# DMA transposes in place of TensorE transposes for the ternary weights of a gated cross-attention and BitLinear block on eight cores

## The chip, the cores and the metric

The kernel runs on the 8 cores of one Trainium2 chip. Each core computes one batch element, and all weights go to every core. The metric is the device time of the slowest core, in microseconds (us). Engines are named as the profile names them: PE is TensorE (PEld its weight loads), DVE is VectorE, ACT is ScalarE, POOL is GpSimd, and SP is the queue from which nearly all DMAs are issued.

## The reference

Per batch element x is [224, 512] and the context is [750, 384], all float32.

```
n   = layernorm(x)
q, k, v = n @ Wq, ctx @ Wk, ctx @ Wv            # 16 heads of 64
x   = x + tanh(g_xattn) * (softmax(q k^T / 8) v @ Wo + bo)
n   = layernorm(x)
# w_fc [2048, 512] and w_proj [512, 2048] are made ternary per row:
#   scale = clip(mean |row|, 1e-5);  tern = clip(round(row / scale), -1, 1)
h   = n @ (tern_fc * scale_fc)^T + gate * (n @ v^T @ fast_b^T @ u^T)     # rank 16
r   = relu(h)^2
x   = x + tanh(g_ffn) * (r @ (tern_proj * scale_proj)^T)
```

The change touches how the two ternary matrices are made and turned round, since PE needs them with the summed dimension on the partitions.

## The kernel before, in words

Everything is written by hand: for each engine there is a list of steps in `ORDER` (lines 113 to 176), and each engine works through its list strictly in that order, with semaphore waits inside each step. A step on PE can carry the PSUM bank that it fills, as `K.2.0@7`. The steps that matter here:

- `V`, `X`, `Q`, `K` (PE): values, transposed x, queries and keys. `Q.p` and `K.p.h` are for a pair of heads. ACT writes the high half (lines 594 and 601), DVE the low half (lines 778 and 786), and SP copies part of it to other partitions (`Q` and `K` in the sync list, lines 507 to 515).
- Per head `i` of 16: `M.i.t` scores for the row maximum (PE line 1006, DVE reduction line 800), `R.i` (the maximum spread and handed on by ACT, line 613), `S.i.b` scores (PE lines 1032 and 1033, exponential on ACT, line 657, two PSUM banks in turn), `A.i.b` weighted values (PE line 1050), `N.i` (ACT copies the sums out, lines 667 and 668), `inv` and `mul` (normalisation on DVE and POOL).
- `P.s.c`: output projection of token tile `s` (two tiles of 112 tokens); `resid.s` and `renorm.s` (DVE: residual, statistics, layer norm); `turn.s` (PE transposes the tile); `turned.s` (ACT high half, DVE low half); `slow`, `F` (first ternary product, PE line 929), `lowrank` with `zget` and `zcut` on DVE (the rank 16 branch); `relu`, `square` on ACT, `high` on DVE, `low` on POOL; `Y` (second ternary product, PE line 1145) and `out`.
- Ternary rows: eight groups `g`, four of w_fc (512 rows each, as 128 partitions by 4 by 512) and four of w_proj (128 rows of 2048). Each group is a tile of 128 by 2048. `rows.g` loads it (SP, ring of three buffers `rows32`), `sum.g` sums |w| on ACT (lines 637 and 641), `rowscale.g` makes the scale (DVE), `tern.g` multiplies by 1/scale and adds the constant ROUND = 1.5 * 2^23, which rounds to an integer (POOL, line 439), `round.g` takes ROUND off again, caps at 1 and writes float16 `tern` (DVE, line 821, one buffer), `T.g.k` (k = 0, 1) turns eight blocks of 128 by 128 on PE into a PSUM bank (line 1060), and DVE copies the bank out with the cap at -1 (line 840) to `fc_t` (groups 0 to 3) or `proj_t` (4 to 7). So there are 16 `T` steps with 128 transposes on PE and 16 copies on DVE.

`slow` and `F` need groups 0 to 3, `Y` needs groups 4 to 7. `T.0.0` stands among the query and key steps of PE's list, and `T.7.1` between the steps of `P.1`.

Of the kernel before, what the change touches and what calls it, by code (L numbers as in the profile page):

```python
# [105 lines left out]
def normalise_rows(eng, x, work, y_bits, out, s):  # L106
# [8 lines left out]
        ctx.0 wv.0.0 ctx.1 wv.1.0 ctx.2 wv.2.0 x.0 wk.0 wk.1 wk.2 wv.0.1 wv.1.1 wv.2.1 wq.0 wq.1 wq.2 bo.0 wq.3  # L115
        rows.1 rows.0 u.0 rows.2 Q.0 rows.3 Q.7 Q.5 K.2.0 K.0.0 Q.3 K.0.1 Q.2 K.2.1 K.1.1 Q.1 Q.6 K.1.0 wo.0
        rows.4 Q.4 K.3.1 K.3.0 rows.5 K.4.0 rows.6 K.4.1 K.5.1 K.5.0 rows.7 K.6.1 K.7.0 K.6.0 K.7.1 out.0 out.1
        out.2
    """,
    "gpsimd": """  # L120
        norm.0 residual.0 tern.0 tern.1 tern.2 tern.3 umake.0 tern.4 mul.0 mul.1 tern.5 tern.6 mul.2 mul.3
        tern.7 mul.4 mul.5 mul.6 low.0 low.1 low.2 low.3 low.4 low.5 low.6 low.7 low.8 low.9 low.10 low.11
# [6 lines left out]
        cut.fb.0 N.1 S.2.0 sum.4 S.2.1 K.3.0 R.3 S.2.2 S.3.0 S.3.1 S.3.2 R.4 K.4.0 N.2 S.4.0 S.4.1 N.3 sum.5
        S.4.2 K.4.1 R.5 N.4 S.5.0 S.5.1 K.5.1 S.5.2 R.6 sum.6 K.5.0 N.5 S.6.0 S.6.1 S.6.2 R.7 N.6 S.7.0 sum.7  # L130
        S.7.1 S.7.2 K.6.1 R.8 N.7 S.8.0 S.8.1 S.8.2 R.9 N.8 S.9.0 S.9.1 S.9.2 K.7.0 K.6.0 K.7.1 R.10 S.10.0 R.11
        N.9 S.10.1 S.10.2 R.12 S.11.0 S.11.1 S.11.2 N.10 S.12.0 R.13 S.12.1 S.12.2 N.11 S.13.0 S.13.1 R.14
        S.13.2 N.12 S.14.0 S.14.1 R.15 N.13 S.14.2 S.15.0 S.15.1 N.14 S.15.2 N.15 turned.0 relu.2 relu.1 relu.0
# [6 lines left out]
        bo.0 cut.wk.0 cut.ctx.2 V.3 cut.ctx.0 cut.wk.2 cut.wk.1 V.5 amax.wq V.11 V.1 V.9 rowscale.0 cut.ctx.1  # L140
        G.wq score.0 round.0 Q.0 K.0.1 rowscale.1 Q.5 Q.7 K.0.0 Q.3 V.7 T.0.0 K.2.0 rowscale.2 M.0.0 Q.2 K.2.1
        M.0.1 rowscale.3 ubound.0 K.1.1 T.0.1 M.1.0 Q.6 FB.0 M.1.1 K.1.0 Q.4 G.z M.2.0 round.1 peak.fb.0 Q.1
        amax.fb U.0 M.2.1 G.fb M.3.0 K.3.1 cut.fb.0 M.3.1 T.1.0 rowscale.4 U.1 M.4.0 K.3.0 T.1.1 M.4.1 round.2
        M.5.0 G.bound K.4.0 M.5.1 inv.0 T.2.1 round.3 M.6.0 T.2.0 inv.1 M.6.1 K.4.1 rowscale.5 M.7.0 T.3.0 K.5.1
        T.3.1 round.4 K.5.0 M.7.1 round.5 T.4.1 M.8.0 rowscale.6 T.4.0 inv.2 T.5.1 M.8.1 round.6 M.9.0 K.6.1
        M.9.1 inv.3 rowscale.7 T.6.0 pscale.0 M.10.0 T.5.0 M.10.1 K.7.0 M.11.0 K.6.0 M.11.1 K.7.1 M.12.0 PB.0
        M.12.1 inv.4 M.13.0 M.13.1 M.14.0 M.14.1 inv.5 M.15.0 M.15.1 inv.6 T.6.1 round.7 inv.7 mul.7 resid.0
        renorm.0 T.7.0 T.7.1 turned.0 zget.0 zcut.0 resid.1 renorm.1 high.0 high.1 high.2 turned.1 high.3 high.4
        high.5 high.6 zget.1 zcut.1 high.7 high.8 high.9 high.10 high.11 high.12 high.13 high.14 high.15 out.0
# [17 lines left out]
        S.14.1 A.13.0 R.15@5 P.0.0 P.0.1 A.13.1 A.13.2 S.14.2 S.15.0 T.6.1@5 A.14.0 S.15.1 A.14.1 A.14.2 S.15.2
        P.0.2 A.15.0 A.15.1 A.15.2 P.0.3 P.0.4 P.0.5 P.0.6 P.0.7 P.1.0 P.1.1 T.7.0@5 P.1.2 T.7.1@6 P.1.3 P.1.4
        turn.0 P.1.5 P.1.6 slow.3.0 lowrank.0 slow.1.0 slow.0.0 slow.2.0 P.1.7 F.2.0 F.2.1 F.1.0 F.1.1 F.0.0
        F.0.1 F.7.0 F.4.0 F.6.0 F.5.0 F.5.1 F.7.1 F.4.1 F.3.0 F.3.1 turn.1 F.6.1 Y.0.0 Y.0.1 Y.0.2 Y.0.3 Y.0.4  # L170
        lowrank.1 Y.0.5 Y.0.6 Y.0.7 Y.0.8 Y.0.9 Y.0.10 F.9.0 F.9.1 Y.0.11 F.11.0 F.12.0 F.10.0 F.10.1 F.8.0
# [1015 lines left out]
```

## Time and profile before

| | us |
|---|---|
| three runs | 214.24, 217.05, 236.67; median 217.05 |
| the profiled execution | 217.72 |
| its span, from the first to the last instruction, slowest core (core 6) | 215.8 |
| spans of the eight cores | 208.7 to 215.8 |

Rows below are from core 6 of the profiled execution; times in a row count from the start of its span. Its time is 1.9 us over the span. "Busy" of PE counts from the start of a matmul to its modelled end, and successive matmuls overlap, so the spacing in the chain of waits, not the mean duration, says what one matmul costs the engine.

### The profile page before, as it was taken

How to read it: one execution, taken by the hardware profiler on the slowest of the kernel's cores; microseconds unless marked ns; L12 is line 12 of the kernel's file. 1: busy time of each engine (PE TensorE's matmuls, PEld its weight loads, DVE VectorE, ACT ScalarE, POOL GpSimd, SP SyncE). 2: the span in 40 equal slices, each digit the busy share in tenths (PEclk: the TensorE clock that was granted, in tenths of full speed). 3: DMA queues.
4: the chain of work that ended last, by engine and by line, in shares of the span. 5: the costliest groups of instructions: out<-in, count | busy, mean ns of one | idle time of the engine just before them, and what ended most of it. 6: DMA issues, size and time to landing. Idle time of an engine off the chain costs nothing.

```text
span 215.8 us, 4077 instructions; the slowest of 8 cores (208.7 to 215.8 us)
## 1 busy us (share of the span) xinstructions
PE 203.9 (95%) x1436; PEld 153.0 (71%) x1436; DVE 147.1 (68%) x298; ACT 116.5 (54%) x268; POOL 53.0 (25%) x73
## 2 busy tenths in 40 slices
PE   5299999999989999899999999999999999999993
PEld 5234444486657987689779888789878646878983
DVE  0115907998999888699979989894516366872353
ACT  0110545998985756756877865557546101571810
POOL 7600202523448700301130404000101000071440
PEclk9859999999999999999999999999999999999999
DMA  1599999601811288024615100100000000000001
...
DMA packets 12323, 20.48 MB, mean 95 GB/s; under 512 B 3408, under 2 KB 6192, under 8 KB 11792
## 3 DMA queue, kind: packets, MB, share of 16 engines
...
## 4 chain that ended last, share of the span: by engine, by line
PE 56%; ACT 1%; DVE 0%; issue 0%
PE ps L1050 15%; PE ps L1145 7%; PE ps L1079 7%; PE ps L929 6%; PE ps L991 5%; PE ps L1006 4%; PE ps L1032 4%; PE ps L1033 4%; PE ps L1060 3%; PE ps L1012 1%; PE ps L1127 1%; PE ps L1100 1%; PE ps L1071 0%; ACT keys_a L607 0%; PE ps L1087 0%; PE ps L335 0%
## 5 line engine op out<-in xcount | busy, mean ns | idle before, releaser
L1050 PE MATMUL ps<-e_room,vals 125*128 125x224 f32 x192 | 43.5, 359 | 0.7 <-ACT e_room L657 0.7
L972 PE MATMUL ps<-proj_t,e_room 128*125 128x512 f32 x72 | 35.0, 634 | 4.1 <-DMA proj_t<-in_wv 4.1
L800 DVE TENSOR_REDUCE row_max<-ps 112x1 bf16<-112x750 f32 x32 | 29.9, 935 | 9.4 <-PE ps L1006 9.2
L1050 PEld LDWEIGHTS ps<-e_room,vals 125*128 125x128 f32 x192 | 34.1, 190 | 3.0 <-ACT e_room L657 1.0
L657 ACT ACTIVATE e_room<-ps,score_scale 125x448 f32<-125x448 f32 x48 | 29.0, 628 | 12.3 <-issue 6.3
L439 POOL TENSOR_SCALAR rows<-rows,fc_inv 128x512 f32<-128x512 f32 (+1 forms) x20 | 19.3, 980 | 41.5 <-DVE fc_inv L813 41.5
L972 PEld LDWEIGHTS ps<-proj_t,e_room 128*125 128x125 f32 x72 | 14.0, 202 | 19.5 <-issue 19.5
L991 PE MATMUL ps<-ctx_s,wk_s 128*128 128x375 f16 x144 | 25.3, 323 | 0.0
L1032 PE MATMUL ps<-q_a,keys_a 128*125 128x224 f16 x96 | 21.2, 260 | 0.0
L1033 PE MATMUL ps<-q_b,keys_b 96*125 96x224 f16 x96 | 21.2, 260 | 0.0
L991 PEld LDWEIGHTS ps<-ctx_s,wk_s 128*128 128x128 f16 x144 | 14.0, 98 | 8.5 <-issue 0.3
L607 ACT ACTIVATE keys_a<-ps 64x375 f16<-64x375 f32 x32 | 15.3, 478 | 6.9 <-PE ps L991 5.3
L804 DVE RECIPROCAL den<-den 128x224 f32<-128x224 f32 x8 | 12.4, 1544 | 9.1 <-ACT early L668 9.1
...
L572 POOL TENSOR_TENSOR vals<-ctx_s,vals 128x224 f16<-128x224 f32 x16 | 9.8, 639 | 32.8 <-DVE vals L906 32.8
L569 POOL TENSOR_TENSOR early<-early,den 128x224 f32<-128x224 f32 x7 | 4.6, 659 | 52.6 <-DVE den L804 52.6
L1006 PE MATMUL ps<-keys_a,q_a 128*112 128x375 f16 x64 | 15.8, 327 | 0.9 <-DVE fc_t L840 0.5
L677 ACT ACTIVATE vals<-ps,relu_scale 128x112 f32<-128x112 f32 x32 | 8.9, 359 | 11.8 <-PE ps L1127 9.6
L1079 PE MATMUL ps<-stage,early 128*112 128x512 f32 x32 | 15.1, 599 | 0.0
L929 PEld LDWEIGHTS ps<-ctx_s,fc_t 128*128 128x128 f16 x256 | 14.2, 98 | 1.0 <-DVE ctx_s L885 0.4
L929 PE MATMUL ps<-ctx_s,fc_t 128*128 128x112 f16 x256 | 14.9, 213 | 0.0
L1145 PE MATMUL ps<-proj_t,vals 128*112 128x256 f16 (+1 forms) x96 | 14.7, 308 | 0.1
...
## 6 DMA issues: line engine op xcount, KB each, us to landing
...
proj_t<-in_wv SPq DMA_DIRECT2D x6, 256.0 KB, 12.2
fc_t<-in_wk SPq DMA_DIRECT2D x3, 512.0 KB, 12.0
keys_b<-keys_a SPq DMA_DIRECT2D x16, 93.8 KB, 2.3
e_room<-in_ctx_t SPq DMA_DIRECT2D x3, 375.0 KB, 10.1
```

Source lines behind the costliest of these rows:

```text
L439: last = eng.tensor_scalar(part, part, inv, ROUND, ALU.mult, ALU.add)
L657: a.activation(e32[:, i % 2, b, :], ps[0:KT, S_BANK + (SBANKS * i + b) % S_RING, 0:2 * NQ], ACT.Exp, scale=score_scale[0:KT, :]).then_inc( ...
L800: v.tensor_reduce(row_max[:, i % 2, t:t + 1], ps[0:SUB, M_BANK:M_BANK + 2, 0:KH], AX.XY, ALU.max).then_inc(done, 1)
L929: mm(hidden(n, k), fc_t[:, d, j * P:(j + 1) * P], xT[:, half, d, tile(n // UNITS)], start=(half == 0 and d == 0), stop=False)
L972: last = mm(ps[0:KT, bank_of["V", i, 0], :], ctx32[:, d * NK + c * KT:d * NK + (c + 1) * KT], wv32[:, d * INNER + half * D:d * INNER + (ha ...
L991: last = mm(bank[:, 0:KH], wk_s[:, wh, d, i * P:(i + 1) * P], ctx_s[:, xh, d, step[2] * KH:(step[2] + 1) * KH], start=(k == 0), stop=(k == ...
L1006: last = mm(ps[0:SUB, M_BANK + half, 0:KH], q_a[:, i, t * SUB:(t + 1) * SUB], keys_a[:, slot, i % 2, half * KH:(half + 1) * KH], start=Tru ...
L1032: mm(dst, keys_a[:, slot, i % 2, keys], q_a[:, i, :], start=True, stop=False)
L1033: last = mm(dst, keys_b[:, slot, i % 2, keys], q_b[:, i, :], start=False, stop=True)
L1050: last = mm(ps[:, A_BANK, 0:NQ], vals[0:KT, c * PAIRS * 3 * DH + cols.start: c * PAIRS * 3 * DH + cols.stop], e32[:, i % 2, b, k * NQ:(k + ...
L1079: last = mm(ps[0:SUB, P_BANK + i, :], o_t[:, c, tile(i)], wo32[:, c, :], start=(c == 0), stop=(c == ICH - 1))
L1145: last = mm(ps[0:SUB, place, cols], r_s[:, j, half, tile(s)], proj_t[:, j, cols], start=(j == 0 and half == 0), stop=(j == HCH - 1 and hal ...
```

## The change

1. `tern.g` (POOL) multiplies by 1/scale and caps at -1 from below. `round.g` (DVE) caps at 1 from above and adds ROUND, in place and in float32. A new step `trim.g` takes ROUND off and writes float16 `tern`, now two buffers: groups 0 to 2 on POOL, groups 3 to 7 on ACT.
2. The PE steps `T.g.k` and their copies on DVE are gone. `T.g` in the sync list is one DMA transpose of the whole 128 by 2048 tile into `fc_t` or `proj_t`. SP issues it only when `trim.g` is done and the transpose before it has landed.
3. `trim.g` waits for the transpose of group g-2 (its buffer), and `rows.g` for `trim.(g-3)`.
4. `fc_t` is laid out by blocks; `fb32` and `fb_sq` live in its last quarter, so `T.3` also waits for `G.z` and `cut.fb`. `diag` lives in `waste`.
5. All five lists are written anew; apart from `T`, `round` and `trim` the steps in them are the same, in another order. Places that the prediction speaks of:

```
sync:   ... rows.0 rows.2 rows.1 u.0 K.0.0 Q.6 Q.0 K.0.1 K.1.1 rows.3 K.2.1 T.0 Q.1 Q.2 rows.4 T.1 K.1.0 Q.7 Q.4
        wo.0 Q.5 K.2.0 rows.5 T.2 Q.3 K.3.0 K.3.1 rows.6 K.4.1 T.3 K.4.0 T.4 rows.7 T.5 K.5.0 K.5.1 T.6 K.6.0
        K.6.1 T.7 K.7.1 K.7.0 out.0 out.2 out.1
gpsimd: norm.0 residual.0 tern.0 trim.0 tern.1 trim.1 tern.2 umake.0 trim.2 tern.3 tern.4 mul.0 tern.5 mul.1 ...
scalar: ... S.0.0 S.0.1 sum.4 Q.5 R.1 S.0.2 ... K.3.1 trim.3 R.3 ... sum.5 ... sum.6 ... S.4.2 trim.4 S.5.1 S.5.0 N.4 trim.5
        ... R.7 sum.7 S.7.0 N.6 trim.6 R.8 ... S.8.2 R.9 trim.7 R.10 ... N.15 turned.0 turned.1 relu.1 ...
vector: ... G.bound M.5.0 cut.fb.0 round.5 ... mul.7 resid.0 renorm.0 resid.1 turned.0 renorm.1 zget.0 zcut.0 turned.1
        zget.1 zcut.1 high.0 ...
tensor: ... P.0.6 P.0.7 P.1.2 P.1.3 P.1.4 P.1.5 P.1.6 P.1.7 turn.0 slow.0.0 slow.2.0 lowrank.0 slow.1.0 slow.3.0 turn.1
        F.1.0 F.1.1 ...
```

The list of PE before had, at the last place: `P.0.7 P.1.0 P.1.1 T.7.0 P.1.2 T.7.1 P.1.3 P.1.4 turn.0 P.1.5 P.1.6 slow.3.0 lowrank.0 slow.1.0 slow.0.0 slow.2.0 P.1.7 F.2.0`, and DVE `mul.7 resid.0 renorm.0 T.7.0 T.7.1 turned.0 zget.0 zcut.0 resid.1 renorm.1`.

```diff
-                last = eng.tensor_scalar(part, part, inv, ROUND, ALU.mult, ALU.add)
+                last = eng.tensor_scalar(part, part, inv, -1.0, ALU.mult, ALU.max)
...
+        def wait_for_tern(eng, group):
+
+            eng.wait_ge(*made[engine_of("round", group)])
+            if group >= TERN_RING:
+                eng.wait_ge(*turned_rows(group - TERN_RING))
...
-                        sp.wait_ge(*made[engine_of("round", i - ROWS_RING)])
+                        sp.wait_ge(*made[engine_of("trim", i - ROWS_RING)])
...
+                elif kind == "T":
+
+                    sp.wait_ge(*made[engine_of("trim", i)])
+                    if i >= 1:
+                        sp.wait_ge(*turned_rows(i - 1))
+                    if i < G_FC:
...
+                        if i == G_FC - 1:
+                            sp.wait_ge(*made["tensor", "G", "z"])
+                            sp.wait_ge(*made[engine_of_low("fb", 0)])
+                        dst = fc_t[:, 4 * i:4 * i + 4, :, :].rearrange("p j c n -> p (j c) n")
+                    else:
...
+                        dst = proj_t[:, :, (i - G_FC) * P:(i - G_FC + 1) * P]
+                    sp.dma_start_transpose(dst, tern[:, i % TERN_RING, :]).then_inc(s_turned[i % TERN_RING], 16)
...
+                elif kind == "trim":
+                    wait_for_tern(pool, i)
+                    g.tensor_scalar(tern[:, i % TERN_RING, :], rows32[:, i % ROWS_RING, :], -ROUND, 1.0, ALU.add,
+                                    ALU.mult).then_inc(done, 1)
...
+                elif kind == "trim":
+                    wait_for_tern(act, i)
+                    a.activation(tern[:, i % TERN_RING, :], rows32[:, i % ROWS_RING, :], ACT.Copy,
+                                 bias=-ROUND).then_inc(done, 1)
...
-                    v.tensor_scalar(tern[:], rows32[:, i % ROWS_RING, :], -ROUND, 1.0, ALU.add,
-                                    ALU.min).then_inc(done, 1)
...
+                    v.tensor_scalar(rows32[:, i % ROWS_RING, :], rows32[:, i % ROWS_RING, :], 1.0, ROUND, ALU.min,
+                                    ALU.add).then_inc(done, 1)
...
-                elif kind == "T":
-                    g, k = i, step[2]
-                    pe.wait_ge(*made["vector", "round", g])
-                    for m in range(8):
...
-                            for group in range(G_FC):
-                                for half in range(2):
-                                    pe.wait_ge(*made["vector", "T", group, half])
+                            for group in range(G_FC - TERN_RING, G_FC):
+                                pe.wait_ge(*turned_rows(group))
```

## Rows read from the trace of the kernel before

**Rows 1.** The page's first part: busy time and share of the span by engine.

```profile
PE 203.9 (95%) x1436; PEld 153.0 (71%) x1436; DVE 147.1 (68%) x298; ACT 116.5 (54%) x268; POOL 53.0 (25%) x73
```

**Rows 2.** The chain that ended last, in order of time: start us, us, what.

```profile
by line: PE ps L1050 14.7%; PE ps L1145 6.6%; PE ps L1079 6.5%; PE ps L929 5.8%; PE ps L991 5.3%; PE ps L1006 3.8%; PE ps L1032 3.7%; PE ps L1033 3.5%; PE ps L1060 2.8%; PE ps L1012 1.1%; PE ps L1127 0.7%; PE ps L1100 0.5%; PE ps L1071 0.4%
...
96.63 0.45 PE ps L1060 x8
...
179.77 1.72 PE ps L1079 x4
...
181.88 0.59 PE ps L1100 x12
182.47 1.18 PE ps L929 x24
```

**Rows 3.** Busy time by stretch: length, then PE, PEld, DVE, ACT, POOL.

```profile
43.60:71.90 28.30, 27.30 (x159) 20.77 (x158) 26.42 (x64) 23.27 (x60) 14.72 (x23) 1.00 0.25 69
73.40:129.70 56.30, 55.40 (x432) 46.49 (x430) 49.66 (x88) 39.09 (x74) 9.38 (x11) 1.00 0.39 126
...
173.96:184.40 10.44, 10.44 (x82) 6.04 (x81) 7.48 (x23) 0.54 (x1) 0.00 (x0) 1.00 0.00 1
```

**Rows 4.** The same of line 1060 alone (PE, PEld).

```profile
43.60:71.90 28.30, 1.22 (x16) 1.06 (x16) 1.00 0.25 69
...
91.15:129.70 38.55, 5.79 (x80) 5.06 (x80) 1.00 0.31 98
```

**Rows 5.** Groups by line and shape: count, busy us, mean ns of one.

```profile
L821 DVE TENSOR_SCALAR tern<-rows 128x2048 f16<-128x2048 f32 x8 | 10.0, 1255 | 0.4 <-POOL rows L439 0.4
...
L1060 PE MATMUL ps<-ident,tern 128*128 128x128 f16 x128 | 9.4, 219 | 0.2 <-ACT q_b L613 0.2
...
L439 POOL TENSOR_SCALAR rows<-rows,fc_inv 128x2048 f32<-128x2048 f32 x4 | 7.9, 1972 | 25.7 <-DVE fc_inv L813 25.7
L641 ACT ACTIVATE waste<-rows 128x2048 f16<-128x2048 f32 x4 | 7.6, 1909 | 1.9 <-DMA rows<-in_w_proj 1.9
...
L840 DVE TENSOR_SCALAR fc_t<-ps 128x1024 f16<-128x1024 f16 x8 | 5.4, 679 | 0.8 <-PE ps L1060 0.7
```

**Rows 6.** Timelines of ACT and PE around `sum.4`: start us, us, instruction, idle before.

```profile
87.34 1.91 ACT L641 ACTIVATE waste<-rows 128x2048 f16<-128x2048 f32 x1 [1.87 <-DMA rows<-in_w_proj]
...
89.92 1.02 PE L1050 MATMUL ps<-e_room,vals 125*128 125x224 f32 x4 [0.69 <-ACT e_room L657]
```

**Rows 7.** Timeline between the output projection and the first ternary product.

```profile
174.22 0.75 DVE L876 SCALAR_TENSOR_TENSOR e_room<-ps,tanh_g,xt 112x512 f32<-112x512 f32 x1 [1.64 <-PE ps L1079]
...
175.01 0.69 DVE L878 BATCH_NORM_STATS2 stats<-e_room 112x6 f32<-112x512 f32 x1
...
178.43 0.55 DVE L107 TENSOR_SCALAR e_room<-e_room,work,y_bits 112x512 f32<-112x512 f32 x1
...
179.22 0.55 PE L1087 MATMUL ps<-ident,e_room 112*128 112x112 f32 x4
...
179.81 0.54 ACT L671 ACTIVATE ctx_s<-ps 128x448 f16<-128x448 f32 x1 [9.24 <-PE ps L1087]
180.38 0.62 DVE L885 SCALAR_TENSOR_TENSOR ctx_s<-ps,ctx_s 128x448 f16<-128x448 f32 x1 [0.22 <-ACT ctx_s L671]
...
182.51 0.33 DVE L889 TENSOR_SCALAR keys_a<-ps,z_scale 128x112 f32<-128x112 f32 x1 [1.50 <-PE ps L1100]
...
183.87 0.34 DVE L896 SCALAR_TENSOR_TENSOR keys_a<-keys_a,masks 128x112 bf16<-128x112 bf16 x1
```

**Rows 8.** DMA issues: operands, count, KB each, median us from issue to landing.

```profile
keys_b<-keys_a SPq DMA_DIRECT2D x16, 93.8 KB, 2.3
...
q_a<-q_a SPq DMA_DIRECT2D x8, 56.0 KB, 2.2
```

**Rows 9.** Timelines of DVE (`round.0`, `M.5.0`) and ACT (`N.4`), for due times.

```profile
50.48 1.23 DVE L821 TENSOR_SCALAR tern<-rows 128x2048 f16<-128x2048 f32 x1 [0.44 <-POOL rows L439]
...
94.93 0.93 DVE L800 TENSOR_REDUCE row_max<-ps 112x1 bf16<-112x750 f32 x1
...
106.15 0.35 ACT L668 ACTIVATE early<-ps 64x224 f32<-64x224 f32 x1
```

More of the change, by code:

```diff
@@ L114 @@
     "sync": """
[L115 to L118, printed above, removed]
+        ctx.0 wv.0.0 ctx.1 wv.1.0 ctx.2 wv.2.0 x.0 wk.0 wk.1 wk.2 wv.0.1 wv.1.1 wv.2.1 wq.0 wq.1 wq.2 wq.3 bo.0
+        rows.0 rows.2 rows.1 u.0 K.0.0 Q.6 Q.0 K.0.1 K.1.1 rows.3 K.2.1 T.0 Q.1 Q.2 rows.4 T.1 K.1.0 Q.7 Q.4
@@ L119 @@
+        wo.0 Q.5 K.2.0 rows.5 T.2 Q.3 K.3.0 K.3.1 rows.6 K.4.1 T.3 K.4.0 T.4 rows.7 T.5 K.5.0 K.5.1 T.6 K.6.0
+        K.6.1 T.7 K.7.1 K.7.0 out.0 out.2 out.1
     """,
     "gpsimd": """
-        norm.0 residual.0 tern.0 tern.1 tern.2 tern.3 umake.0 tern.4 mul.0 mul.1 tern.5 tern.6 mul.2 mul.3
-        tern.7 mul.4 mul.5 mul.6 low.0 low.1 low.2 low.3 low.4 low.5 low.6 low.7 low.8 low.9 low.10 low.11
-        low.12 low.13 low.14 low.15
+        norm.0 residual.0 tern.0 trim.0 tern.1 trim.1 tern.2 umake.0 trim.2 tern.3 tern.4 mul.0 tern.5 mul.1
@@ L124 @@
+        tern.6 mul.2 tern.7 mul.3 mul.4 mul.5 mul.6 low.0 low.1 low.2 low.3 low.4 low.5 low.6 low.7 low.8 low.9
+        low.10 low.11 low.12 low.13 low.14 low.15
     """,
     "scalar": """
-        tanh.0 peak.ctx.2 V.0 V.2 peak.wk.1 V.10 V.6 V.8 peak.wq.1 cut.wk.0 cut.ctx.2 X.3 cut.wk.2 cut.ctx.0
-        cut.wk.1 X.1 peak.wq.3 X.2 X.0 sum.0 cut.ctx.1 sum.1 Q.0 K.0.1 Q.5 K.0.0 Q.7 K.2.0 Q.3 sum.2 Q.2 K.2.1
-        sum.3 V.4 K.1.1 Q.1 Q.6 K.1.0 R.0 fbsq.0 Q.4 R.1 S.0.0 S.0.1 S.0.2 S.1.0 S.1.1 N.0 S.1.2 K.3.1 R.2
@@ L129 @@
[L129 to L133, printed above, removed]
@@ L140 @@
[L140 to L144, printed above, removed]
@@ L145 @@
[L145 to L149, printed above, removed]
@@ L150 @@
-        out.1 out.2
+        peak.ctx.0 peak.ctx.1 amax.ctx copies.0 peak.wk.0 norm.0 peak.wk.2 amax.wk peak.wq.0 G.ctx_wk V.7
+        peak.wq.2 cut.wk.2 cut.ctx.0 cut.ctx.1 bo.0 cut.wk.0 amax.wq V.5 cut.ctx.2 cut.wk.1 G.wq score.0
+        rowscale.0 Q.6 Q.0 V.11 K.0.0 round.0 V.1 rowscale.1 K.0.1 K.1.1 K.2.1 V.9 M.0.0 round.1 Q.2 Q.1 M.0.1
+        V.3 rowscale.2 M.1.0 rowscale.3 Q.3 ubound.0 K.1.0 M.1.1 Q.7 Q.4 M.2.0 round.2 Q.5 M.2.1 K.2.0 M.3.0
+        rowscale.4 U.0 FB.0 peak.fb.0 amax.fb M.3.1 K.3.0 round.3 M.4.0 K.3.1 G.z U.1 M.4.1 G.fb inv.0
@@ new lines @@
+        rowscale.5 G.bound M.5.0 cut.fb.0 round.5 M.5.1 round.4 M.6.0 inv.1 M.6.1 K.4.0 K.4.1 M.7.0 rowscale.6
+        K.5.0 M.7.1 K.5.1 M.8.0 inv.2 M.8.1 round.6 M.9.0 rowscale.7 pscale.0 M.9.1 round.7 M.10.0 K.6.0 K.6.1
+        M.10.1 inv.3 M.11.0 M.11.1 K.7.1 M.12.0 K.7.0 M.12.1 M.13.0 inv.4 M.13.1 M.14.0 PB.0 M.14.1 M.15.0 inv.5
+        M.15.1 inv.6 inv.7 mul.7 resid.0 renorm.0 resid.1 turned.0 renorm.1 zget.0 zcut.0 turned.1 zget.1 zcut.1
+        high.0 high.1 high.2 high.3 high.4 high.5 high.6 high.7 high.8 high.9 high.10 high.11 high.12 out.0
@@ L167 @@
[L167 to L171, printed above, removed]
@@ L354, in flamingo_core @@
         s_rows = [sem(f"rows_in{n}") for n in range(ROWS_RING)]
+        s_turned = [sem(f"rows_turned{n}") for n in range(TERN_RING)]
         s_keys = [sem(f"keys_in{n}") for n in range(KEY_RING)]
@@ L1138, in _ @@
                             pe.wait_ge(*made["vector", "zget", 1])
-                        for group in range(G_FC, GROUPS):
-                            for half in range(2):
-                                pe.wait_ge(*made["vector", "T", group, half])
+                        for group in range(GROUPS - TERN_RING, GROUPS):
+                            pe.wait_ge(*turned_rows(group))
                     if j % UNIT == 0:
```

110 lines of the change are left out of this document (56 added, 54 removed).

## The prediction, made before any run of the change

> **What bounds the kernel now.** I read the page's busy shares first: PE is busy for 95% of the span, DVE 68%, ACT 54%, POOL 25% [rows 1]. A busy PE may still wait, so next comes the chain that ended last. It is PE, piece after piece, from 91.15 us to the end; line 1060, the turning of the ternary rows, holds 2.8% of the span in it, 6.0 us, and a whole step of eight transposes costs 0.45 us there, though one transpose lasts 219 ns from issue to end [rows 2, 5]. So from 91 us on, PE work taken out is time taken out. Before that the stretches by engine show another picture: between 43.6 and 71.9 us DVE is busy for 26.42 of 28.30 us, and PE waits for keys and row maxima in turn [rows 3]. There a PE step taken out gives little by itself. The rows of line 1060 by stretch say where the 16 steps lie: two (16 transposes) in the DVE stage, ten (80) between 91.15 and 129.70 us [rows 4]; of the other four, one lies at about 86 us, one late in the attention and two among the last projection steps.
>
> **The change part by part.** The sum is made against the profiled execution: 217.7 us, of which 215.8 are its span; that is 0.7 us above the median of the three runs, 217.05.
>
> 1. PE's transposes go: 16 x 0.45 = 7.2 us of PE work [rows 2]. Fourteen of the steps lie where PE sets the pace and count in full. The two in the DVE stage count only as far as DVE gets faster. It loses two copies of 0.68 us there [rows 5], but the keys and queries before the first scores keep their length and the rewritten list puts two value copies and `round.1` ahead of them. I take 0.4 of 0.9 us, so 0.5 us is lost (0 to 0.9).
>
> 2. DVE's sixteen copies of 0.68 us go, 10.8 us [rows 5]. Beyond 91 us DVE is not on the chain, so this counts for nothing there except safety. `round` stays with eight runs. Its new form writes float32 in place and is not in the trace. The nearest row is `round` itself, 1.26 us [rows 5]; the other end is the two-operand form of 448 columns at 0.62 us [rows 7], which would make 2.8 us of 2048 columns and add 12.6 us to DVE, about what the copies give back. I take 1.26, the same operation on the same tile.
>
> 3. `trim` on POOL, three of about 1.97 us by the row of `tern` with the same tile [rows 5]. POOL is busy for a quarter of the span [rows 1]; its own next steps cover this. Behind `trim.2`, which waits for the landing of `T.0`, stand `tern.3`, `tern.4` and `mul.0`.
>
> 4. `trim` on ACT, five of about 1.91 us by the row of `sum.4` to `sum.7`, which pass the same tile through ACT [rows 5]: 9.55 us, all between heads 1 and 9. In before's times that is from 73.4 to 129.7 us, where ACT is busy for 39.09 of 56.30 us [rows 3]. With 48.6 us of work in a stage that loses eleven PE steps (5.0 us) and the stall of part 5, ACT would be busy for 96% of it. That is the price if the cover fails (rival B). I cost it at nothing, because each trim stands where PE has other work: after `trim.6`, for example, PE still has a key step, a weighted step and `M.9.1` between `S.7.1` and the scores that need the next exponential. `sum.5` to `sum.7` are blocks of the same length, and only `sum.4` shows a PE wait behind it.
>
> 5. That wait goes. `sum.4` sits 1.87 us waiting for its rows, ACT's exponentials queue behind it, and PE stands for 0.69 us [rows 6]. In the new sync list `rows.4` follows `Q.2`, ahead of `K.1.0`, `wo.0` and four query copies that it used to follow. 0.7 us saved.
>
> 6. The DMA transposes, eight of 512 KB from SBUF to SBUF. No row shows one. The shortest landing between SBUF places is 2.2 us, for 56 KB; at that row's rate 512 KB takes 20.1 us, at the rate of the 93.8 KB row 12.6 us, and the step between the two rows (0.1 us for 37.8 KB) makes 3.4 us [rows 8]. I keep 2.2 and 20.1 as ends and take 3.4, from the two rows that differ in size alone. The value hardly matters while it is short. Waits added on SP: `T.0` stands ahead of `Q.1` and `Q.2`, `T.1` (behind the landing of `T.0`) ahead of `K.1.0`, `Q.7`, `Q.4` and `wo.0`, `T.3` (behind `cut.fb`) ahead of `K.4.0` and `T.4`, `T.5` ahead of both halves of `K.5`. Those are wanted one to five heads later. The tightest new wait is `trim.5` on ACT, which needs `T.3` landed: `cut.fb` follows `M.5.0`, which ends at 95.9 us, and `trim.5` follows `N.4`, which ends at 106.5 us [rows 9]. So 10.6 us are free. Behind `trim.5` are the exponentials, and PE waits for those.
>
> 7. The stage between projection and F loses its cover, and this is the step that I think matters. `T.7` and two projection steps filled it; now the list puts all of `P.1` ahead of `turn.0` and nothing beside the chain that follows. Counted from the start of `resid.0`: resid and statistics take 1.5 us (174.22 to 175.70), the layer norm 3.3 us (to 178.98) [rows 7]. The six remaining `P.1` steps at 0.86 us each (four records of line 1079 are two steps, 1.72 us [rows 2]) end at 4.9. `turn.0` ends at about 5.35. DVE does `resid.1` first (5.15 to 6.65), then the low half of `turned.0`, 0.62 us, to 7.25; PE starts `slow` at 7.45 and has stood for 2.1 us. Four slow steps of 0.39 and `lowrank.0` of 0.59 [rows 2] take it to 9.6, but `turn.1` waits for `renorm.1`, 3.3 us on DVE behind `turned.0`, to 10.7: 1.1 us. Then `zget.0` and `zcut.0`, 1.7 us (182.51 to 184.21 [rows 7]), come behind `renorm.1` and hold `F.1.0` to 12.4, while PE has only `turn.1`: 1.3 us. Together 4.5 us; now the same stretch shows PE busy for 10.44 of 10.44 us [rows 3]. Busy hides some tenths of overlap, so I take 4.0 (0 to 4.5; nothing if the two tiles overlap better than I count).
>
> Sum: -7.2 + 0.5 - 0.7 + 4.0 = -3.4, so 214.3 us for this execution, and 213.7 us off the median.
>
> A rule against this change. The transposes on PE cost 56 ns each in the chain (0.45 us by eight [rows 2]). The Trainium skill, page "VectorE: DVE Perf Modes", section "The three transpose paths", gives 390 ns for a 128 by 128 transpose on TensorE and 1309 ns through the DMA crossbar, and prefers TensorE where PSUM will do. The trace is far below the first figure; no run here shows the second. If the sixteen blocks of a tile went one by one, an estimate from that page is 20.9 us a tile, which is rival C. By another figure of the Trainium skill, 261 GB/s in "DMA: Bandwidth & Descriptors", section "Latency and other measured facts", the estimate is 2.0 us, and rival C is void.
>
> **The rivals.** A, the full gain: the stage of part 7 stays covered, or the idle time moves to where DVE used to be late. Then -7.2 - 0.7 = -7.9 at best, 209 to 210 us. For it: PE is the chain for 121 us, and DVE, which was 93% busy early [rows 3], is lighter by 10.8 us. Against it: the lists, counted above, show a chain of three DVE steps with no PE work beside it.
>
> B, ACT becomes the bound between heads 1 and 9. The highest share that ACT holds over a long stretch now is 23.27 of 28.30, 82% [rows 3]; at a share of 90%, 48.6 us of work take 54.0 us against the 50.6 that I assume: +3.4, 217 to 218 us. Against it: the sums of the same length pass now.
>
> C, the slower one: a transpose moves its tile block by block. At the 56 KB row's rate, 20.1 us, eight in a row from the end of `trim.0` (50.48 + 1.23 + 1.97 = 53.7 us [rows 5, 9]) land at 214.5 us, and all of `Y` (6.6% of the span in the chain, 14.2 us [rows 2]) comes after: at least 231 us. It decides before that: past 10.6 us each, `trim.5` waits for `T.3` and then `trim.7` for `T.5`, some 2 us for each further microsecond, so the kernel is over 2% slower from about 14.5 us a transpose. At 12.6 us it costs 4 us and the forecast becomes 218. For it: nothing shows such a DMA. Against it: the 0.1 us between 56 and 94 KB says that length is cheap.
>
> **How the numbers follow.** Forecast (212 to 216 us) 0.40; A 0.35; B 0.12; C 0.13. A measurement of this kernel can tell about 2% from no change, 4.3 us here. The forecast lies inside that, with a tail of 0.05 on the fast side; A is beyond it; B lies inside but for 0.03; C is beyond it on the other side. Faster 0.40, same 0.44, slower 0.16. The range takes in A but for its lower end and the unknown prices of parts 2, 4 and 6 up to a transpose of about 14 us: 207.5 to 221 us. For the likeliest case alone it is 212 to 216.
>
> **What would show it.** Right: line 1060 gone and the chain still PE; waits of PE of 1 to 2 us each before `slow.0.0`, `turn.1` and `F.1.0`; no wait of ACT on a DMA at a trim; `sum.4` without its wait; transposes landing in 2 to 10 us. Wrong: PE waits for exponentials between heads 1 and 9 (B); ACT's trims or PE's `Y` waiting for a transpose (C); PE unbroken between projection and F (A).

## The result, and the profile after

The changed kernel takes 248.0 us (median of four; 246.58 to 248.2), 1.150 times the kernel before (95% interval 1.143 to 1.156): 15% slower, where the prediction said 213.7. The profiled execution took 248.2 us with a span of 246.5 us on core 3; the other cores lie between 237.8 and 244.8. In some executions the cores of one die show a lower granted clock than the others and the time is some per cent longer; all times from here on are of the other executions, so a2_slow_fc below has none and hl1_both one, and the profiles of h1_held and hl1_both are read on cores that kept the higher clock.

First the busy times of the changed kernel and, below them, its TensorE in 40 equal slices of the span with the granted clock in tenths.

```profile
PE 206.8 (84%) x1308; PEld 152.8 (62%) x1308; DVE 153.7 (62%) x282; ACT 125.4 (51%) x273; POOL 99.8 (41%) x76
...
PE   6199999996779679059799974999999996799994
...
PEclk9769999997999979759999996899999999989999
```

Against [rows 1], PE's instructions went from 1436 to 1308, as the change intends, but its share fell from 95% to 84%, because the span is 31 us longer; its busy time rose from 203.9 to 206.8 us. DVE was to lose 10.8 us of copies and went from 147.1 to 153.7. POOL went from 53.0 to 99.8 us. Three `trim` of 1.90 us explain 5.7 of these 46.8. The chain that ended last, between 45 and 110 us, by line, says who sets the pace there:

```profile
by line: POOL rows L441 47.3%; issue 16.1%; POOL proj_t L453 4.6%; DVE rows L858 3.8%; DVE row_max L839 2.9%; POOL tern L591 2.9%; DVE q_b L820 2.6%; DVE vals L468 2.2%; DVE fc_scale L851 2.2%; POOL rden L446 2.0%; DVE wk_s L800 1.8%; DVE k
```

Line 441 is `divide_rows`, the helper of `tern`: nearly half of this chain. The chain of the kernel before is followed back to about 89 us only; there it is PE, and POOL has no entry [rows 2]. The groups by line and shape (count, busy us, mean ns of one, idle before and its releaser):

```profile
L441 POOL TENSOR_SCALAR rows<-rows,fc_inv 128x512 f32<-128x512 f32 x16 | 31.6, 1992 | 6.2 <-DVE fc_inv L852 6.2
L441 POOL TENSOR_SCALAR rows<-rows,fc_inv 128x2048 f32<-128x2048 f32 x4 | 28.6, 7158 | 6.1 <-DVE fc_inv L852 6.1
L858 DVE TENSOR_SCALAR rows<-rows 128x2048 f32<-128x2048 f32 x8 | 17.6, 2201 | 9.3 <-POOL rows L441 9.3
L680 ACT ACTIVATE tern<-rows 128x2048 f16<-128x2048 f32 x5 | 9.5, 1903 | 9.2 <-DVE rows L858 9.2
L591 POOL TENSOR_SCALAR tern<-rows 128x2048 f16<-128x2048 f32 x3 | 5.7, 1897 | 2.7 <-DVE rows L858 2.7
```

The reader is to compare the second line with [rows 5]: same line of code, same tile, same engine, 7158 ns against 1972. Only the second operation of the instruction and its constant changed, from `add` to `max`. Both forms of `trim` cost about what was forecast, 1.90 us for 1.97 and 1.91. `round` (L858) has a mean of 2201 ns and waits 9.3 us for POOL. Its eight runs are not alike. Here is the worst one, in the timelines of DVE, POOL and PE (start us, us, instruction, idle before):

```profile
94.06 1.11 DVE L829 SCALAR_TENSOR_TENSOR keys_a<-ps,keys_a 64x375 f16<-64x375 f32 x2
97.20 8.17 DVE L858 TENSOR_SCALAR rows<-rows 128x2048 f32<-128x2048 f32 x1 [2.03 <-POOL rows L441]
105.41 0.94 DVE L839 TENSOR_REDUCE row_max<-ps 112x1 bf16<-112x750 f32 x1
...
89.26 15.04 POOL L441 TENSOR_SCALAR rows<-rows,fc_inv 128x512 f32<-128x512 f32 x5
...
98.25 0.92 PE L1071 MATMUL ps<-e_room,vals 125*128 125x224 f32 x4
107.55 1.04 PE L1079 MATMUL ps<-ident_b,proj_t 128*128 128x128 bf16 x8 [8.37 <-DVE keys_a L829]
```

Two things happen one after the other. DVE stands 2.03 us until `tern.3` is done, and then its own `round.3`, 1.22 us elsewhere, takes 8.17 us: POOL is in the long `tern.4`, which ends at 104.3 us, 1.1 us before `round.3`. The row maximum, the keys and PE (8.37 us) stand behind it, since DVE works its list in order. At 143 us the same happens to the four small `diag` instructions beside `tern.7`: 7.43 us together.

PE loses more than its idle time. In the stretch 95 to 125 us of the changed kernel its busy time and clock are (length; PE, PEld, DVE, ACT, POOL; clock, DMA share, GB/s):

```profile
95.00:125.00 30.00, 19.57 (x123) 16.54 (x122) 26.20 (x36) 16.46 (x28) 17.09 (x5) 0.83 0.27 66
```

The granted clock has a mean of 0.83 there, where before it was 1.00 [rows 3]. It fell while PE stood for those 8.37 us, to a mean of 0.66. From 107.5 to 112.0 us PE is busy for 4.46 of 4.50 us at a clock of 0.50, which is 1.2 GHz, the lower of its two levels; from 112.0 to 118.0 us the mean is back at 0.99.

At the end stage the timeline of PE shows the three holes that the prediction counted:

```profile
209.57 0.96 PE L950 MATMUL ps<-ctx_s,fc_t 128*128 128x112 f16 x16 [2.03 <-DVE ctx_s L906]
212.60 0.60 PE L1101 MATMUL ps<-ident,e_room 112*128 112x112 f32 x4 [0.70 <-DVE e_room L108]
214.21 0.22 PE L1140 MATMUL ps<-keys_a,u_t 128*128 128x112 bf16 x1 [1.00 <-DVE keys_a L917]
```

And the DMA issues show the transposes landing in 7.1 and 4.9 us (median of four each):

```profile
fc_t<-tern SPq DMA_TRANSPOSE x4, 7.1
proj_t<-tern SPq DMA_TRANSPOSE x4, 4.9
```

### The profile page after: what moved, and what is told of

The parts are those of the page before. It is cut to its first block, busy times and chain, and to the rows that moved or that the text cites. A ratio compares the mean times of both kernels' runs of the same rounds, so it can differ in the third digit from the quotient of the medians.

```text
span 246.5 us, 3776 instructions; the slowest of 8 cores (237.8 to 246.5 us)
## 1 busy us (share of the span) xinstructions
PE 206.8 (84%) x1308; PEld 152.8 (62%) x1308; DVE 153.7 (62%) x282; ACT 125.4 (51%) x273; POOL 99.8 (41%) x76
## 4 chain that ended last, share of the span: by engine, by line
PE 54%; DVE 19%; POOL 16%; issue 5%; DMA 4%; SPq 0%; DVEq 0%; POOLq 0%
POOL rows L441 12%; PE ps L993 12%; PE ps L1071 11%; PE ps L1093 6%; PE ps L1157 6%; PE ps L950 5%; DMA proj_t<-in_wv 4%; DVE row_max L839 3%; PE ps L1027 3%; DVE waste L887 3%; PE ps L1053 3%; PE ps L1054 3%; PE ps L1012 2%; DVE rows L858 2%; DVE g_inv L763 2%
## 5 line engine op out<-in xcount | busy, mean ns | idle before, releaser
L441 POOL TENSOR_SCALAR rows<-rows,fc_inv 128x512 f32<-128x512 f32 (+1 forms) x20 | 60.2, 3025 | 12.3 <-DVE fc_inv L852 12.3
L839 DVE TENSOR_REDUCE row_max<-ps 112x1 bf16<-112x750 f32 x32 | 32.3, 1008 | 15.3 <-PE ps L1027 14.9
L1071 PEld LDWEIGHTS ps<-e_room,vals 125*128 125x128 f32 x192 | 35.8, 197 | 1.8 <-ACT early L707 0.7
L1012 PE MATMUL ps<-ctx_s,wk_s 128*128 128x375 f16 x144 | 26.3, 331 | 0.2 <-issue 0.2
L858 DVE TENSOR_SCALAR rows<-rows 128x2048 f32<-128x2048 f32 x8 | 17.6, 2201 | 9.3 <-POOL rows L441 9.3
L1053 PE MATMUL ps<-q_a,keys_a 128*125 128x224 f16 x96 | 22.8, 276 | 0.0
L1054 PE MATMUL ps<-q_b,keys_b 96*125 96x224 f16 x96 | 22.6, 274 | 0.0
L1002 PE MATMUL ps<-early,stage 128*128 128x224 f32 x64 | 15.3, 387 | 5.0 <-DVE vals L468 2.4
L950 PE MATMUL ps<-ctx_s,fc_t 128*128 128x112 f16 x256 | 16.4, 219 | 2.0 <-DVE ctx_s L906 2.0
L1002 PEld LDWEIGHTS ps<-early,stage 128*128 128x128 f32 x64 | 12.7, 207 | 7.8 <-DVE vals L468 3.2
L950 PEld LDWEIGHTS ps<-ctx_s,fc_t 128*128 128x128 f16 x256 | 15.1, 102 | 3.4 <-DVE ctx_s L906 2.2
## 6 DMA issues: line engine op xcount, KB each, us to landing
stage<-in_wo SPq DMA_DIRECT2D x1, 2048.0 KB, 10.8
```

Of the source, the lines that this page charges most:

```text
L441: last = eng.tensor_scalar(part, part, inv, -1.0, ALU.mult, ALU.max)
L839: v.tensor_reduce(row_max[:, i % 2, t:t + 1], ps[0:SUB, M_BANK:M_BANK + 2, 0:KH], AX.XY, ALU.max).then_inc(done, 1)
L858: v.tensor_scalar(rows32[:, i % ROWS_RING, :], rows32[:, i % ROWS_RING, :], 1.0, ROUND, ALU.min, ALU.add).then_inc(done, 1)
L950: mm(hidden(n, k), fc_t[:, j, d, :], xT[:, half, d, tile(n // UNITS)], start=(half == 0 and d == 0), stop=False)
L1002: last = mm(bank[:, 0:NQ], stage[:, d * INNER + i * P:d * INNER + (i + 1) * P], xT32[:, d, :], start=(d == 0), stop=(d == DCH - 1))
L1012: last = mm(bank[:, 0:KH], wk_s[:, wh, d, i * P:(i + 1) * P], ctx_s[:, xh, d, step[2] * KH:(step[2] + 1) * KH], start=(k == 0), stop=(k == ...
```

## The experiments

Five causes could lie behind the loss. T1: GpSimd's `tern` with `max` is the slow instruction, and what waits for it. T2: the DMA transposes. T3: the holes at the end. T4: the trims on ScalarE. T5: the new lists themselves. Ratios are to the kernel before, with their 95% intervals. Code is shortened: `rows32[g]`, `tern[ring]` and `tern[:]` stand for the tile of the group, and signals and most waits are left out.

**e1_pool_adds.** The changed kernel, POOL back to its old operation pair, the cap at -1 moved into `round`:

```
-  eng.tensor_scalar(part, part, inv, -1.0, ALU.mult, ALU.max)            # POOL, tern
+  eng.tensor_scalar(part, part, inv, ROUND, ALU.mult, ALU.add)
-  v.tensor_scalar(rows32[g], rows32[g], 1.0, ROUND, ALU.min, ALU.add)    # DVE, round
+  v.tensor_scalar(rows32[g], rows32[g], ROUND + 1.0, ROUND - 1.0, ALU.min, ALU.max)
```

> The changed kernel with the two capping steps moved between engines: GpSimd's tern is (mult inverse, add rounding constant) as before the change, and VectorE's round caps the rounded number on both sides in place, (min constant+1, max constant-1); trims, transposes by DMA and all orders stay. Same result. T1 (GpSimd's max is what is slow): GpSimd's rows go back to about 0.73 us for 512 columns and 1.97 for 2048, its busy time from 99.8 to about 59 us, no round stays above 2 us, and the kernel takes 213 to 220 us. T2 (the DMA transposes), T4 (the trims on ScalarE) and T5 (the new orders by themselves) leave what they cost in: 235 us or more if one of them is the main cause.

212.6 to 215.6 us in six runs, ratio 0.990 (0.983 to 0.996). Its busy times and groups:

```profile
PE 198.2 (94%) x1308; PEld 147.7 (70%) x1308; DVE 138.3 (65%) x282; ACT 125.1 (59%) x273; POOL 59.0 (28%) x76
```
```profile
L441 POOL TENSOR_SCALAR rows<-rows,fc_inv 128x2048 f32<-128x2048 f32 x4 | 7.9, 1978 | 6.7 <-DVE fc_inv L852 6.7
L858 DVE TENSOR_SCALAR rows<-rows 128x2048 f32<-128x2048 f32 x8 | 9.8, 1219 | 0.1
```

Same shape, 1978 ns; `round` 1219 ns with no wait. Two instructions' operations are all that separates 248 from 214 us, and VectorE's is not the slow one: its old pair takes 1.21 to 1.23 us in the changed kernel wherever nothing holds it. T2 to T5 cannot be the main cause, since all of them are still in. The spans say where the 34.7 us between the two profiled executions lie: PE idle 246.5 - 206.8 = 39.7 us in the changed kernel and 211.8 - 198.2 = 13.6 in this one, 26.1 us; and PE busy 8.6 us longer for the same 1308 instructions. In the stretch of the changed kernel shown above this kernel has

```profile
95.00:125.00 30.00, 29.65 (x195) 24.46 (x194) 27.55 (x40) 27.09 (x47) 5.29 (x4) 1.00 0.64 125
```

**e2_before_pool_max.** The kernel before, with that one operation; the rounding constant is left out on both engines, so the weights are cut but not rounded:

```
-  last = eng.tensor_scalar(part, part, inv, ROUND, ALU.mult, ALU.add)
+  last = eng.tensor_scalar(part, part, inv, -1.0, ALU.mult, ALU.max)
-  v.tensor_scalar(tern[:], rows32[g], -ROUND, 1.0, ALU.add, ALU.min)
+  v.tensor_scalar(tern[:], rows32[g], 0.0, 1.0, ALU.add, ALU.min)
```

> The kernel before with GpSimd's tern alone changed to (mult inverse, max -1), as the changed kernel has it; the rounding constant is left out on both engines, so the weights of the feed-forward part are cut but not rounded. No other edit. T1: GpSimd's rows take 1.99 us for 512 columns (16 of them) and 7.16 for 2048 (4), some 41 us more on GpSimd, VectorE's rounds wait, and the time rises by 10 to 30 us, to 227 to 247. If the order of the operations on GpSimd does not matter (T2 to T5), within 2% of 217.

244.9 and 245.6 us, ratio 1.134 (1.121 to 1.147): most of the loss, 29 us, without the lists, trims or transposes of the change.

```profile
L439 POOL TENSOR_SCALAR rows<-rows,fc_inv 128x2048 f32<-128x2048 f32 x4 | 28.6, 7152 | 19.4 <-DVE fc_inv L813 19.4
```
```profile
L821 DVE TENSOR_SCALAR tern<-rows 128x2048 f16<-128x2048 f32 x8 | 17.1, 2141 | 9.8 <-POOL rows L439 9.8
```

**m1_forms.** The disputed cost by itself, appended behind e1_pool_adds: eight operation pairs on POOL, a round of DVE instructions beside each.

> e1_pool_adds with a measurement appended behind the end: on a free 128x2048 tile of 4 bytes GpSimd runs, one at a time, (mult, add), (mult, max), (mult, min), (add, mult), (min, max), max alone, (min, add), (mult, add); beside each VectorE runs twice a one-input 128x2048 pass in place, a 128x224 copy from PSUM and a 128x512 product of two SBUF tiles. T1: (mult, add) and (add, mult) take 1.9 to 2.0 us, every form with max or min 5 to 8 us. If VectorE is held, its instructions beside a slow form take up to the length of that form; the appended part adds 45 to 70 us. If the length on GpSimd comes from something else in the kernel (the tile, the neighbours), all forms take the same.

The timeline of POOL, in the order of that list (the first line is (mult, add)):

```profile
208.80 3.19 POOL L616 TENSOR_SCALAR rows<-rows 128x2048 f32<-128x2048 f32 x1 [2.91 <-DVEq L946]
215.12 8.18 POOL L616 TENSOR_SCALAR rows<-rows 128x2048 f32<-128x2048 f32 x1 [3.12 <-DVEq L954]
225.70 7.08 POOL L616 TENSOR_SCALAR rows<-rows 128x2048 f32<-128x2048 f32 x1 [2.40 <-DVEq L954]
237.59 1.90 POOL L616 TENSOR_SCALAR rows<-rows 128x2048 f32<-128x2048 f32 x1 [4.81 <-DVEq L954]
244.30 1.89 POOL L616 TENSOR_SCALAR rows<-rows 128x2048 f32<-128x2048 f32 x1 [4.81 <-DVEq L954]
251.01 5.37 POOL L616 TENSOR_SCALAR rows<-rows 128x2048 f32<-128x2048 f32 x1 [4.82 <-DVEq L954]
261.19 7.09 POOL L616 TENSOR_SCALAR rows<-rows 128x2048 f32<-128x2048 f32 x1 [4.81 <-DVEq L954]
273.09 1.90 POOL L616 TENSOR_SCALAR rows<-rows 128x2048 f32<-128x2048 f32 x1 [4.81 <-DVEq L954]
```

One arithmetic operation with one `max` or `min` takes 7.1 us (8.18 where DVE's pass ran beside its start), `max` alone 5.37; (mult, add) and (add, mult) take 1.90 (3.19 in the first line, where again DVE's pass ran beside it). The expectation was wrong for (min, max): 1.89 us. So `max` is not slow in every form: beside `min` it is fast, while with an arithmetic operation or alone it is slow. DVE beside them (L950 the one-input pass, L951 the copy from PSUM, L952 the product of two SBUF tiles):

```profile
215.12 1.23 DVE L950 TENSOR_SCALAR rows<-rows 128x2048 f32<-128x2048 f32 x1 [0.18 <-DVE rows L952]
216.38 0.39 DVE L951 COPY rows<-ps 128x224 f32<-128x224 f32 x1
216.80 4.45 DVE L952 TENSOR_TENSOR rows<-rows 128x512 f32<-128x512 f32 x1
221.29 3.09 DVE L950 TENSOR_SCALAR rows<-rows 128x2048 f32<-128x2048 f32 x1
224.41 0.39 DVE L951 COPY rows<-ps 128x224 f32<-128x224 f32 x1
224.84 0.69 DVE L952 TENSOR_TENSOR rows<-rows 128x512 f32<-128x512 f32 x1
225.71 8.15 DVE L950 TENSOR_SCALAR rows<-rows 128x2048 f32<-128x2048 f32 x1 [0.18 <-DVE rows L952]
...
237.60 2.97 DVE L950 TENSOR_SCALAR rows<-rows 128x2048 f32<-128x2048 f32 x1 [0.18 <-DVE rows L952]
```

A one-input pass over 4-byte SBUF data that starts 0.01 us behind a POOL instruction, as in six of the eight rounds, ends 1.1 us after it, whatever POOL does: 8.15 us beside 7.08, 2.97 beside 1.90. In the first two rounds the pass kept its 1.22 and 1.23 us and POOL took 1.0 to 1.3 us longer. The product is held too (4.45 against 0.69); the copy from PSUM is not (0.39 while POOL runs). The Trainium skill, "SBUF — State Buffer", section "SBUF: two separate sides", describes a port pair shared by VectorE and GpSimd as an exclusive lock that whoever starts first keeps for the whole instruction. For the one-input pass the trace agrees in seven of the eight rounds; in the first POOL began 0.22 us ahead by the profile, and yet it was POOL that took longer. The product ended at 221.25 us while POOL's instruction lasted to 223.30, so it was let go earlier than that sentence has it.

**e3_no_turning.** T2, the transposes: e1_pool_adds with plain copies, which leave the two matrices unturned.

```
-  sp.dma_start_transpose(dst, tern[:, i % TERN_RING, :])
+  sp.dma_start(dst, tern[:, i % TERN_RING, :].rearrange("p (a n) -> p a n", n=P))
```

> e1_pool_adds with each of the eight DMA transposes replaced by a plain DMA copy of the same 128x2048 tile to the same place, so that the two weight matrices reach TensorE unturned. T1: nothing waits for a transpose, so within 1% of e1_pool_adds. T2 (transposing occupies the queues or holds SyncE): at least 4 us faster than e1_pool_adds.

212.0 and 213.2 us, within 1% of e1_pool_adds (median 213.8). The plain copies of 512 KB land in 7.7 and 4.1 us, e1's transposes in 6.4 and 4.3. Turning costs at most about 1 us here over moving, and no engine waits for a transpose in e1_pool_adds. T2 is out.

**e4_old_tail.** T3: e1_pool_adds with the lists of PE, ACT, DVE and SP behind the attention as before the change (`P.1.4 turn.0 P.1.5 P.1.6 slow.3.0 ...`, `resid.1` behind `zcut.0`, `turn.1` behind `F.3.1`).

> e1_pool_adds with the orders behind the attention as they were before the change (output projection of the second half of the rows beside the first half's normalization, turn.1 behind the first units of the feed-forward part). By step 7 of the prediction the three holes there were 3.7 us long in the changed kernel: 2 to 4 us faster than e1_pool_adds. If another wait takes the place of the holes, within 1% of e1_pool_adds.

210.8 to 211.7 us in three runs, ratio 0.977 (0.970 to 0.985): some 2.5 us under e1_pool_adds, and the fastest of all kernels here, under both the kernel before and the changed one. On every core it has one hole of 2.33 or 2.34 us, before `turn.0`. On cores 2 and 6 of e1_pool_adds the three holes are as long as in the changed kernel: 2.03 + 0.69 + 0.99 = 3.7 us on core 6, where the granted clock stays at 1.00. On the other six they sum to 2.3 (2.03 before `slow.0.0` and 0.28 before `F.1.0` on core 0). On five of its cores (0, 2, 3, 4 and 7) the clock is 0.86 to 0.89 from 174 to 186 us; here it is 1.00 from 170 to 186 us on seven of the eight cores. How the 2.5 us divide between shorter holes and the clock was not tried.

**e5_cap_on_vector and e6_both.** T4: no trims; DVE takes the constant off into 16 bits and caps at -1 in a second pass (e6 adds the lists of e4).

```
+  v.tensor_scalar(tern[ring], rows32[g], -ROUND, 1.0, ALU.add, ALU.min)   # round
+  v.tensor_scalar(tern[ring], tern[ring], -1.0, None, ALU.max)            # trim, now on DVE
```

> From e1_pool_adds, all orders kept: VectorE's round takes the constant off and caps at 1 into 16 bits, as before the change, and the cap at -1 is a second VectorE instruction in place on the 16-bit tile, 128x2048, right behind it; the eight trims on GpSimd and ScalarE are gone (3 x 1.90 and 5 x 1.91 us). Same result. If the trims cost time in e1_pool_adds (rival B of the prediction, T4), 3 us or more faster than it; if they lie under TensorE's work, within 1% of it, with the second VectorE instruction 0.3 to 1.2 us each.

> e5_cap_on_vector with the orders behind the attention of e4_old_tail. If the two edits add up, the smaller of the gains of each over e1_pool_adds and their sum bound it: 208 to 212 us. Where the trims were covered anyway, as e4_old_tail, 211.5 within 1%.

222.0 to 223.0 us (ratio 1.027, 1.005 to 1.049) and 221.2 to 223.4 (1.025, 1.008 to 1.042): slower than e1_pool_adds by 8 to 10. The second pass takes 0.70 us each, 5.6 us on DVE; and `round`, which now writes the two-buffer tile, waits 4.6 us for a transpose to land:

```profile
L860 DVE TENSOR_SCALAR tern<-rows 128x2048 f16<-128x2048 f32 x8 | 9.8, 1220 | 4.6 <-DMA fc_t<-tern 4.6
```

Taking the trims off ACT and POOL moves their wait onto DVE, and both expectations missed on that. So these runs do not price the trims where they were. What shows them covered is the chain that ended last in e1_pool_adds: PE holds 79% of it, ACT 0%, and POOL has no entry. T4 is out.

**a1_slow_proj, a2_slow_fc, a2_again.** The slow pair in half of the groups only (`-1.0 if g >= G_FC else ROUND` and so on, or `<`).

> The changed kernel with the slow form left only in groups 4 to 7 (one 128x2048 instruction each, 4 x 7.16 us); groups 0 to 3 as in e1_pool_adds. T1 by length: these four carry 20.8 of the 41 us that GpSimd gained, and the waits of 98.8 us and 145.8 us in the trace of the changed kernel (8.5 and 5.6 us of TensorE) stand in their stretch: 228 to 240.

> The other half: the slow form only in groups 0 to 3 (16 instructions of 128x512, 1.99 us each); groups 4 to 7 as in e1_pool_adds. 20.2 of the 41 us are here, but TensorE's holes in that stretch (54 to 84 us) sum to about 10 us: 222 to 232. a1 and a2 together should lie about 33 us above twice e1_pool_adds if the parts add.

> a2_slow_fc once more, the slow form only in groups 0 to 3. Its undisturbed cores showed spans of 225 to 231: 226 to 233 us, with a1_slow_proj's 228 the sum of the two gains over e1_pool_adds is 27 to 33 of the 33.8.

a1_slow_proj 227.1 and 229.0 us; a2_slow_fc has no time, a2_again 229.8, 231.9 and 232.6 (ratio 1.072, 1.060 to 1.084). Over e1_pool_adds' 213.8 that is 14 and 18 us, 32 of the 34: the two halves add, and a1 came out at the low edge of its expectation. They cost in different ways. In a1 DVE is busy for 151.3 us (138.3 in e1_pool_adds) and DVE stands for only 0.1 us ahead of `round`: DVE's own instructions are held by the four long ones. In a2 DVE is busy for 139.9 us and `round` waits 9.4 us: the rows come late.

**How POOL's time reaches the end: h1_held, l1_late, l2_late, hl1_both, s1_split.** Behind each `tern` of e1_pool_adds, h1 adds caps of a spare tile that nothing waits for; l1 and l2 add cells that the rows wait for; hl1 the caps of h1 with the rows waiting. s1 is the changed kernel with the long instruction in four.

```
h1  divide_rows(g, i).then_inc(done, 1)
    for part in [spare[:, 0:320]] * 4 if i < G_FC else [spare[:, 0:297]] * 5:
        own(g.tensor_scalar(part, part, 1.0, -1.0, ALU.mult, ALU.max))
l2  divide_rows(g, i)
    for k in range(150):                                  # 51 in l1
        last = g.memset(spare[:, 150 * i + k:150 * i + k + 1], 0)
    last.then_inc(done, 1)
s1  width = D                                             # 4 x 512 in every group
```

> e1_pool_adds with GpSimd kept as long busy as in the changed kernel by work that nothing waits for: behind each of its tern steps it caps a spare tile by (mult, max), 4 x 320 columns for the groups of the first matrix and 5 x 297 for those of the second, some 41 us in all; the tern results themselves come as early as in e1_pool_adds. If VectorE's loss in the changed kernel is that its own instructions are held while GpSimd runs the slow form, the time comes out at 230 to 248; if the loss is that VectorE and TensorE wait for late rows, within 4% of e1_pool_adds, 213 to 224.

> The counterpart of h1_held: e1_pool_adds with each group's tern step made as late as in the changed kernel without the slow form: behind its divisions GpSimd writes 51 single-column cells (98 ns each by the profile, 5.0 us a group, 40 us in all) and signals only then. If the waits for late rows are the larger part of the 33 us between the changed kernel and e1_pool_adds, 230 to 245; if VectorE held by the slow form is, 215 to 228. h1_held gave 227, so that 11.7 of the 33 us come with the hold alone in pieces of 1.25 us; were the two simply to add, l1_late would come out near 236.

> l1_late with 150 cells of one byte in place of 51: by the 34 ns from one to the next that l1_late showed, each group's rows are signalled 5.1 us late, 41 us in all, as in the changed kernel, and GpSimd runs no slow form. If late rows alone explain the 33.8 us, 240 to 249; if they explain none beyond what l1_late showed, 221 to 225; if its 8.0 us for 1.75 grow in proportion, 237.

> h1_held with the signal of tern behind the caps of the spare tile: rows as late as in the changed kernel and GpSimd as long in the slow form, in pieces of about 1.25 us; the arithmetic is e1_pool_adds'. If late rows and the hold together are the whole cause, 240 to 249, the time of the changed kernel; if the hold adds nothing to late rows, as l2_late within 1%; if something else in the changed kernel's operations matters, under 235.

> The changed kernel with the four 128x2048 instructions of groups 4 to 7 on GpSimd cut into four of 128x512 each (4 x 1.99 = 7.96 us in place of 7.16). If a VectorE instruction loses the whole length of a GpSimd instruction once it is caught, the holes of 8.5 and 5.6 us shrink and the time falls to 238 to 244; if GpSimd's lateness decides, 247 to 251.

h1_held: 225.4 to 227.0 us (ratio 1.044, 1.029 to 1.058), between the two ranges. It did not test what it was made for: `round` stayed at 1270 ns (core 1), so pieces of 1.25 us hold DVE hardly at all. The spare work delays POOL's own next steps instead: it makes up 20.6% of the chain between 40 and 130 us on that core. l1_late: 221.5 and 222.1 us, but its cells followed each other in 34 ns, so the rows came 1.75 us late and not 5.0. l2_late, 5.0 us late: 242.8 to 242.9 us (1.125, 1.117 to 1.133). hl1_both: 243.0. Both bring back most of the loss with e1's arithmetic. But the unbroken run of cells in l2 held DVE as well (`round` 2172 ns), so l2 does not separate the two. s1_split does, as far as any:

```profile
L858 DVE TENSOR_SCALAR rows<-rows 128x2048 f32<-128x2048 f32 x8 | 10.7, 1341 | 20.9 <-POOL rows L441 20.9
```

240.2 and 241.8 us: `round` is back at 1341 ns and DVE's busy time at 137.0 us (153.7 in the changed kernel), so the hold is gone. The waits of `round` for POOL grew to 20.9 us, and 7 of the 34 us went, although POOL works longer (4 x 1.99 in place of 7.16). In hl1_both too DVE is not held (139 us), and its one run, 243.0 us, is about as slow. So late rows without any hold are enough for some 27 us, and being held by one long instruction costs about 7 more. The two are no separate terms: by a1, what is late in s1 was in part a hold in the changed kernel.

**e7_round_on_pool.** e4_old_tail with `round` on POOL by the fast pair (min, max).

> e4_old_tail with round as well on GpSimd, by (min, max), which m1_forms measured at 1.89 us for 128x2048 like (mult, add), in place behind each tern; VectorE loses its eight rounds (8 x 1.22 = 9.8 us). Same result. If VectorE's time in the attention's first half still limits e4_old_tail, 2 to 5 us faster than its 211.5; if TensorE does (94% busy), within 1% of it; if GpSimd's longer busy time holds VectorE again, 2 us or more slower.

212.8 and 213.8 us, about 1% above e4_old_tail. DVE loses 9.8 us and nothing is gained; as POOL takes on eight instructions of 1.89 us (m1_forms) for it, the run does not show what DVE's time is worth by itself.

## Why the prediction was wrong

The step that failed is part 3. It priced the new `trim` on POOL, and for POOL's load it took the busy share of the kernel before: "POOL is busy for a quarter of the span; its own next steps cover this." The change also gives POOL's `tern` another operation pair, as item 1 of the section on the change says, and the prediction carried it on at the price of before. That term, 16 x (1.99 - 0.73) + 4 x (7.16 - 1.97) = 41 us of POOL by the profiles' means (0.73 us for the 512-column form in the trace before), stands nowhere in the sum or the bounds, and none of the rivals has it. By e1_pool_adds and e2_before_pool_max it is worth 34 and 29 us of time: POOL's own steps did not cover it, since VectorE stood for late rows or was held, and TensorE behind it. A bound would have been in reach: `tern`'s pair was as unseen in the trace as the DMA transpose, for which ends of 2.2 and 20.1 us were given.

The other parts, with their terms:

- Part 1: line 1060 is gone, as forecast; no run prices its 7.2 us alone. The chain did not stay PE: that expectation failed between 45 and 110 us.
- Part 2: `round`'s new form at 1.26 us held, 1.22 where it runs alone. DVE's copies were counted as nothing, and e7_round_on_pool, which takes a further 9.8 us off DVE and gains nothing, is in line with that.
- Part 3, the trims: 1.97 forecast, 1.90 measured. Their cover held in e1_pool_adds, where POOL is not in the chain.
- Part 4: 1.91 forecast, 1.90 measured, and covered: ACT has 0% of e1_pool_adds' chain. Rival B is void.
- Part 5: no wait of `sum` for rows is left.
- Part 6: 3.4 us was too low; 7.1 and 4.9 landed, inside the bounds. No engine waits for a transpose in the changed kernel, and e3_no_turning shows a price of about 1 us at most. Rival C is void.
- Part 7: 4.5 us counted, 4.0 taken; 2.03 + 0.70 + 1.00 = 3.7 measured, at the three places that were named. The mechanism was right. The price was too high, since the older lists, with 2.3 us of holes left, give back 2.5 us in e4_old_tail.

With part 3's term taken out of the kernel the forecast is almost met: e1_pool_adds has a median of 213.8 us. That is in part luck. The forecast started from 217.05, while the kernel before ran at a median of 215.8 beside e1_pool_adds, so the gain was 2.0 us and not 3.4. And it says that the other terms roughly add up, not that each is right, since parts 6 and 7 missed in size.

The Trainium skill, "GPSIMD Engine Reference", section "4.1 Engine selection", puts add, mul and max on a tile together and calls one-input operations on GpSimd roughly line-rate. m1_forms agrees for (mult, add) and (min, max) at 1.9 us per 2048 columns and differs by a factor of 3.7 for (mult, min), 7.08 us; in the changed kernel (mult, max) takes 7.16 us against the 1.98 of (mult, add) in e1_pool_adds. The measurement decides.
